# Attention values on four column tiles of 32, with the row sums on tiles of their own

**Trace summary.** How to read it: one execution, slowest core, us unless ns; L and a number is a source line. 1 busy time by engine, 2 the same in 40 slices (tenths; PEclk the granted TensorE clock), 3 DMA queues, 4 the chain that set the end, 5 groups by cost and what they waited for, 6 DMA issues and landing times.

```text
span 3831.0 us, 37814 instructions; the slowest of 8 cores (3813.6 to 3831.0 us)
## 1 busy us (share of the span) xinstructions
PE 2952.5 (77%) x12324; PEld 929.8 (24%) x12324; DVE 1411.7 (37%) x1953; ACT 2398.2 (63%) x2675; POOL 107.7 (3%) x201
## 2 busy tenths in 40 slices
PE   0377749998888898889888888888988871576665
PEld 0133314222222222222222222222222210232222
DVE  3466664222143224232233233323223332545454
ACT  3400000799889798888898988878988860233333
POOL 1000100000000000000000000000000001000000
PEclk9999979999999999999999999999999985898888
DMA  7512223200000100100101010010010016041321
GB/s 174 167 44 49 52 43 61 41 10 5 25 29 17 43 17 30 33 24 26 35 23 31 13 39 30 21 39 17 29 34 27 19 58 131 12 110 55 91 75 66
DMA packets 173274, 176.57 MB, mean 46 GB/s; under 512 B 112656, under 2 KB 137232, under 8 KB 173088
## 3 DMA queue, kind: packets, MB, share of 16 engines
q1 hardware_dynamic: 145792, 100.71, 10.7%
q0 software_dynamic: 22688, 65.07, 6.3%
q10 hardware_dynamic: 4608, 8.39, 0.6%
HBM read 96.49 MB, written 67.14 MB: 43 GB/s over the span
## 4 chain that ended last, share of the span: by engine, by line
PE 61%; DVE 19%; issue 7%; ACT 5%; DVEq 3%; DMA 3%; SPq 1%; ACTq 1%; POOL 0%; POOLq 0%
PE ps_o L550 25%; PE ps_sc L540 16%; DVE stage L960 10%; PE ps_sc L478 6%; PE ps_k L647 3%; PE ps_w L579 3%; PE ps_sc L528 3%; PE ps_wo L636 2%; PE ps_bcj L567 2%; ACT exp_sb L718 1%; DMA wk_sb<-wk 1%; DVE sq_sb L840 1%; DVE stage L955 1%; DVE xrT_sb L999 1%; DVE xkT_sb L1003 1%
## 5 line engine op out<-in xcount | busy, mean ns | idle before, releaser
L718 ACT ACTIVATE exp_sb<-ps_sc,bias_cols 128x1024 bf16<-128x1024 f32 x2048 | 2089.9, 1165 | 453.3 <-PE ps_sc L540 441.3
L550 PE MATMUL ps_o<-exp_sb,v_sb 128*65 128x512 bf16 x4096 | 1301.7, 401 | 28.0 <-DVE stage L955 24.6
L540 PE MATMUL ps_sc<-qtc_sb,kT_sb 64*128 64x512 bf16 x4096 | 821.2, 391 | 129.8 <-ACT exp_sb L718 35.0
L955 DVE COPY stage<-ps_o 65x512 f32<-65x512 f32 x128 | 82.2, 682 | 1439.6 <-PE ps_o L550 1439.6
L540 PEld LDWEIGHTS ps_sc<-qtc_sb,kT_sb 64*128 64x128 bf16 x4096 | 242.7, 93 | 1059.4 <-issue 1059.4
L550 PEld LDWEIGHTS ps_o<-exp_sb,v_sb 128*65 128x65 bf16 x4096 | 294.2, 111 | 545.5 <-issue 538.3
L960 DVE RECIPROCAL stage<-stage 1x512 f32<-1x512 f32 x112 | 367.1, 3315 | 5.5 <-issue 0.4
L636 PE MATMUL ps_wo<-wrt_sb,xrT_sb 128*128 128x512 bf16 x512 | 127.8, 411 | 137.2 <-DVE xkT_sb L1005 83.7
L689 ACT ACTIVATE nmag_sb<-prod_sb 1x8 f32<-1x8 f32 x1 | 0.2, 209 | 370.3 <-DVE prod_sb L852 370.3
L661 PE MATMUL ps_wo<-wvt_sb,kact_sb 128*128 128x512 bf16 x512 | 133.9, 425 | 110.3 <-DVE gg_sb L1025 98.1
L579 PE MATMUL ps_w<-wo_sb,at_sb 128*128 128x512 bf16 x512 | 145.6, 436 | 77.2 <-DVE wo_sb L897 69.7
(11 more groups left out here) (113 smaller groups left out, 1611.8 us busy)
## 6 DMA issues: line engine op xcount, KB each, us to landing
x_sb<-x SPq DMA_DIRECT2D x64, 512.0 KB, 5.0
x_h<-x1r_sb POOLq DMA_DIRECT2D x32, 512.0 KB, 3.0
x1c_sb<-x_h POOLq DMA_DIRECT2D x8, 2048.0 KB, 14.6
out<-ob_sb SPq DMA_DIRECT2D x8, 2048.0 KB, 8.4
xa_h<-xa_sb ACTq DMA_DIRECT2D x32, 256.0 KB, 5.0
qt_h<-qstage POOLq DMA_DIRECT2D x64, 128.0 KB, 2.1
qtc_sb<-qt_h SPq DMA_DIRECT2D x16, 512.0 KB, 5.4
attn_h<-attnb SPq DMA_DIRECT2D x128, 64.0 KB, 2.2
```

The costliest lines, as they stand in the source:

```text
L540: mm = e.matmul(ps_sc[:, (bp + r2) * 512:(bp + r2 + 1) * 512], kT_sb[lo:lo + 64, pj * S + kt * 128:pj * S + (kt + 1) * 128], qtc_sb[lo:lo ...
L550: mm = e.matmul(ps_o[r2][0:65, :], v_sb[:, kt * HW + hh * 65:kt * HW + hh * 65 + 65], exp_sb[:, eo + r2 * 512:eo + r2 * 512 + 512], start= ...
L718: e.activation(exp_sb[:, eo:eo + 1024], ps_sc[:, bp * 512:(bp + 2) * 512], AF.Exp, bias=bias_cols[:, pj:pj + 1], scale=0.125).then_inc(s_e ...
L955: e.tensor_copy(stage_sb[si][0:65, :], ps_o[r2][0:65, :]).then_inc(s_aev, 1)
```

**Timings so far.**

| | before |
|---|---|
| time, median of 3 runs | 3953.04 us (3837.53 to 4010.35) |
| the profiled execution: time | 3832.67 us |
| its span, slowest core | 3831.0 us (all cores 3813.6 to 3831.0) |
| TensorE busy / weight loads | 2952.5 us (77%) / 929.8 us (24%) |
| ScalarE busy | 2398.2 us (63%) |
| VectorE busy | 1411.7 us (37%) |
| granted TensorE clock, the 8 cores | 0.927 to 0.931 |

**Computes.**

```python
def attn(x):
    x = layernorm(x)
    q, k, v = heads(x @ Wq), heads(x @ Wk), heads(x @ Wv)
    scores = einsum('bhqd,bhkd->bhqk', q, k) / 8
    out = einsum('bhqk,bhkd->bhqd', softmax(scores), v)
    return merge_heads(out) @ Wo
def ffn(x):                    # x_prev: x shifted by one token
    r = sigmoid((mu_r * x + (1 - mu_r) * x_prev) @ W_r.T)
    k = (mu_k * x + (1 - mu_k) * x_prev) @ W_k.T
    return r * (square(relu(k)) @ W_v.T)
x = x + layernorm(attn(x))
x = x + layernorm(ffn(layernorm(x)))
```

**Change tried.** The v matrix loses its column of ones (64 columns a head). The values of a pair become four matmuls of 32 columns, each on a column tile of its own (`tile_position=(0, 32*j)`), all into one bank: tiles 0 and 2 hold the first head, tiles 1 and 3 the second. The columns of Wv and the rows of Wo are reordered on the host so that a pair's columns lie as (first half of head 0, first half of head 1, second halves). The row sums come from matmuls with a 128x32 block of ones on the same four column positions into the second bank, once for two steps: tiles 0 and 1 take the even step, tiles 2 and 3 the odd one. Each sum so stands on 32 partitions already, and the broadcast matmuls go. VectorE copies the even sums and both halves of the values, adds the odd sums, takes one reciprocal of 64x512 and multiplies; it releases the banks (`s_aev`) behind the addition. The ScalarE reciprocal at the end of a block goes. The ring of exponentials grows from 3 to 4 steps, and ScalarE no longer waits for the previous pair's last values.

```diff
-HW = H * 65
+HW = H * 64
-        exp_sb = Pc(nc.sbuf_tensor("exp_sb", [128, 3072], BF16))
+        exp_sb = Pc(nc.sbuf_tensor("exp_sb", [128, 4096], BF16))
             def values(pj, kt):
-                eo = (kt % 3) * 1024
-                for r2 in range(2):
-                    hh = 2 * pj + r2
-                    mm = e.matmul(ps_o[r2][0:65, :],
-                                  v_sb[:, kt * HW + hh * 65:kt * HW + hh * 65 + 65],
-                                  exp_sb[:, eo + r2 * 512:eo + r2 * 512 + 512],
-                                  start=(kt == 0), stop=(kt == KT - 1))
+                eo = (kt % 4) * 1024
+                for j in range(4):
+                    e.matmul(ps_o[0][32 * j:32 * j + 32, :],
+                             v_sb[:, kt * HW + pj * 128 + 32 * j:kt * HW + pj * 128 + 32 * j + 32],
+                             exp_sb[:, eo + (j % 2) * 512:eo + (j % 2) * 512 + 512],
+                             start=(kt == 0), stop=(kt == KT - 1), tile_position=(0, 32 * j))
+
+            def sums(kt):
+
+                for j in range(4):
+                    eo = ((kt + j // 2) % 4) * 1024 + (j % 2) * 512
+                    mm = e.matmul(ps_o[1][32 * j:32 * j + 32, :], onesw[:, 0:32],
+                                  exp_sb[:, eo:eo + 512],
+                                  start=(kt == 0), stop=(kt == KT - 2), tile_position=(0, 32 * j))
                 return mm
 
             def values_tail(idx):
                 for kt in (KT - 2, KT - 1):
                     e.wait_ge(s_exp, idx * KT + kt + 1)
-                    values(idx % NP, kt).then_inc(s_mm2, 1)
-
-            def sums_broadcast(idx):
-...
+                    values(idx % NP, kt)
+                sums(KT - 2).then_inc(s_mm2, 1)
...
                         if kt == 8:
-                            if pj > 0:
-                                sums_broadcast(idx - 1)
...
                         if kt == 2 and idx >= 1:
-                            e.wait_ge(s_aev, 2 * idx)
+                            e.wait_ge(s_aev, idx)
                         if kt >= 2:
                             values(pj, kt - 2)
+                        if kt >= 3 and kt % 2 == 1:
+                            sums(kt - 3)
...
                 values_tail(last)
-                sums_broadcast(last)
...
                         e.wait_ge(s_sct, idx * KT + kt + 1)
-                        if kt < 2 and idx >= 1:
-                            e.wait_ge(s_mm2, 2 * idx - 1 + kt)
...
-                    if pj == NP - 1:
-                        e.wait_ge(s_aev, 2 * (idx + 1))
...
-                            e.activation(stage_sb[si][64:65, :], stage_sb[si][64:65, :], AF.Ln)
...
-            e.memset(v_sb[:], 1.0)
...
-                    e.wait_ge(s_mm2, 2 * (idx + 1))
-                    for r2 in range(2):
-                        si = (idx % 2) * 2 + r2
-                        e.tensor_copy(stage_sb[si][0:65, :], ps_o[r2][0:65, :]).then_inc(s_aev, 1)
-                    e.drain()
-                    if pj < NP - 1:
-                        for r2 in range(2):
-                            si = (idx % 2) * 2 + r2
-                            e.reciprocal(stage_sb[si][64:65, :], stage_sb[si][64:65, :]).then_inc(s_rec, 1)
-                    e.wait_ge(s_bct, 2 * (idx + 1))
+                    e.wait_ge(s_mm2, idx + 1)
+                    if idx >= 1:
+                        e.wait_ge(s_amu, 2 * idx)
+                    e.tensor_copy(rec_sb[0:64, :], ps_o[1][0:64, :])
+                    for lh in range(2):
+                        e.tensor_copy(pv_sb[lh][0:64, :], ps_o[0][64 * lh:64 * lh + 64, :])
+                    e.drain()
+                    e.tensor_tensor(rec_sb[0:64, :], rec_sb[0:64, :], ps_o[1][64:128, :],
+                                    ALU.add).then_inc(s_aev, 1)
+                    e.drain()
+                    e.reciprocal(rec_sb[0:64, :], rec_sb[0:64, :]).then_inc(s_rec, 1)
+                    e.drain()
...
+                    for lh in range(2):
+                        e.tensor_tensor(attnb_sb[lh][0:64, :], pv_sb[lh][0:64, :], rec_sb[0:64, :],
                                         ALU.mult).then_inc(s_amu, 1)
...
+    pair = lambda a: a.reshape(D, NP, 2, 2, 32).transpose(0, 1, 3, 2, 4).reshape(D, D)
```

More of the change, by code:

```diff
@@ L106, in build_nc @@
         s_rec = sem("s_rec")
-        s_bct = sem("s_bct")
         s_amu = sem("s_amu")
@@ L138, in build_nc @@
         ones128b = P(nc.sbuf_tensor("ones128b", [128, 1], BF16))
-        ones128f = P(nc.sbuf_tensor("ones128f", [128, 64], F32))
+        onesw = P(nc.sbuf_tensor("onesw", [128, 64], BF16))
         bias_cols = P(nc.sbuf_tensor("bias_cols", [128, NP], F32))
@@ L142, in build_nc @@
         muk_sb = P(nc.sbuf_tensor("muk_sb", [128, CT], F32))
-        stage_sb = [P(nc.sbuf_tensor(f"stage{i}", [128, 512], F32)) for i in range(4)]
-        attnb_sb = [P(nc.sbuf_tensor(f"attnb{i}", [64, 512], BF16)) for i in range(2)]
+        pv_sb = [P(nc.sbuf_tensor(f"pv{i}", [128, 512], F32)) for i in range(2)]
+        rec_sb = P(nc.sbuf_tensor("rec_sb", [128, 512], F32))
+        attnb_sb = [P(nc.sbuf_tensor(f"attnb{i}", [128, 512], BF16)) for i in range(2)]
         qm_sb = P(nc.sbuf_tensor("qm_sb", [1, 2 * NP * QC], F32))
@@ L170, in build_nc @@
         ps_bcj = Pc(nc.psum_tensor("ps_bcj", [128, 512], F32))
-        ps_bc = [ps_bcj[0:64, :], ps_bcj[64:128, :]]
         ps_w3 = Pc(nc.psum_tensor("ps_w3", [128, 512], F32))
@@ L340, in run_sync @@
                     e.wait_ge(s_amu, 2 * (idx + 1))
-                    for r2 in range(2):
-                        hg = 2 * pj + r2
-                        e.dma_start(out=attn_hbm[hg * 64:(hg + 1) * 64, qc * 512:(qc + 1) * 512],
-                                    in_=attnb_sb[r2][:]).then_inc(d_attn[idx % 2], 16)
+                    for lh in range(2):
+                        r0 = pj * 128 + lh * 64
+                        e.dma_start(out=attn_hbm[r0:r0 + 64, qc * 512:(qc + 1) * 512],
+                                    in_=attnb_sb[lh][0:64, :]).then_inc(d_attn[idx % 2], 16)
                 if qc >= 1:
@@ L428, in run_gpsimd @@
             e.wait_ge(s_amu, 2 * NIDX)
-            e.wait_ge(s_mm2, 2 * NIDX)
+            e.wait_ge(s_mm2, NIDX)
             e.wait_ge(s_wot, 2 * NTI)
@@ L558, in values_tail @@
                     e.wait_ge(s_exp, idx * KT + kt + 1)
-                    values(idx % NP, kt).then_inc(s_mm2, 1)
-            def sums_broadcast(idx):
-                e.wait_ge(s_rec, 2 * (idx + 1))
-                if idx >= 1:
-                    e.wait_ge(s_amu, 2 * idx)
-                for r2 in range(2):
-                    si = (idx % 2) * 2 + r2
-                    e.matmul(ps_bc[r2], ones128f[64:65, :], stage_sb[si][64:65, :],
-                             start=True, stop=True, tile_position=(64, 64 * r2)).then_inc(s_bct, 1)
+                    values(idx % NP, kt)
+                sums(KT - 2).then_inc(s_mm2, 1)
             def out_proj(ti, ec):
@@ L784, in run_vector @@
             e.memset(ones128b[:], 1.0)
-            e.memset(ones128f[:], 1.0)
+            e.memset(onesw[:], 1.0)
             e.memset(ceps2_sb[:], EPS * EPS)
@@ L882, in run_vector @@
                         e.wait_ge(s_pjt, nuse + 1)
[L883 to L888, removed]
+                        v0 = (ch * 4 + it) * HW + ec * 512
+                        e.tensor_tensor(v_sb[:, v0:v0 + 512], ps_sc[:, b * 512:(b + 1) * 512],
+                                        bvb_sb[:, ec * 512:(ec + 1) * 512], ALU.add).then_inc(s_pjv, 1)
                         nuse += 1
@@ L951, in run_vector @@
                         first_stats(t)
-                    e.wait_ge(s_mm2, 2 * (idx + 1))
-                    for r2 in range(2):
-                        si = (idx % 2) * 2 + r2
-                        e.tensor_copy(stage_sb[si][0:65, :], ps_o[r2][0:65, :]).then_inc(s_aev, 1)
-                    e.drain()
-                    if pj < NP - 1:
-                        for r2 in range(2):
-                            si = (idx % 2) * 2 + r2
-                            e.reciprocal(stage_sb[si][64:65, :], stage_sb[si][64:65, :]).then_inc(s_rec, 1)
-                    e.wait_ge(s_bct, 2 * (idx + 1))
+                    e.wait_ge(s_mm2, idx + 1)
[4 more added lines that the diff above has]
+                        e.tensor_copy(pv_sb[lh][0:64, :], ps_o[0][64 * lh:64 * lh + 64, :])
+                    e.drain()
+                    e.tensor_tensor(rec_sb[0:64, :], rec_sb[0:64, :], ps_o[1][64:128, :],
[3 more added lines that the diff above has]
+                    e.drain()
                     if idx >= 1:
                         e.wait_ge(d_attn[(idx - 1) % 2], 32 * ((idx - 1) // 2 + 1))
-                    for r2 in range(2):
-                        si = (idx % 2) * 2 + r2
-                        e.tensor_tensor(attnb_sb[r2][:], stage_sb[si][0:64, :], ps_bc[r2],
+                    for lh in range(2):
```

(4 more changed lines are left out.)

**Effect.** The edit saved 1.1% of the run time.

| | before | after |
|---|---|---|
| time, median | 3895.36 us (4 runs, 3837.53 to 4010.35) | 3795.64 us (4 runs, 3794.49 to 3798.47) |
| ratio to before | | 0.9892 (95% interval 0.9868 to 0.9916) |
| span, slowest core | 3831.0 us | 3796.8 us |
| granted TensorE clock, the 8 cores | 0.927 to 0.931 | 0.914 to 0.918 |
| TensorE busy | 2952.5 us (77%) | 2686.8 us (71%) |

The change made the kernel 1.1% faster, about 41 us.

A forecast was written before the change was run, and what follows sets the result against it. Attention's 2,048 key steps were taken as bound by ScalarE, 1.01 us each. Terms of -118, +88 and -30 us gave -60 us, 3,773 us from the profiled execution, put at 3,790 us for the higher median; range 3,690 to 3,950.

The forecast's parts named there:

- a median before of 3,953 us: Starting time: the median of before lies above the profiled execution, so the forecast went from 3,773 to 3,790 us.
- Cheaper matmuls inside the step bring nothing: Attention's key steps: ScalarE takes 1.01 us a step and TensorE less, so cheaper matmuls there give nothing.
- The four column tiles run together: Value and sum matmuls: if tiles overlap, values about 0.3 us, sums 0.15, with scores 0.77 us a step, under 1.01.
- The strongest way to the other side: Tiles overlap only two by two: 1.16 us a step, +307 us, about 4,100 us; slower by over 2%: 0.25.
- The broadcast's removal gains 118 us, 2.1 us in each of 56 pairs: Eighth step: without TensorE's reciprocal wait and broadcasts, ScalarE idles about 2.1 us less, 56 times: -118 us.
- The later release costs 88 us, 1.4 us in each of 63 pairs: Next pair's values wait for VectorE's three copies and addition, about 1.4 us later, idling ScalarE 63 times: +88 us.
- The block boundaries gain 30 us: Eight block boundaries: the ScalarE reciprocal chain goes, estimated at -30 us.
- Nothing ahead of attention: Before attention: the prediction held no term for this part of the kernel.
- The sum, -60 us, and 3,790 us: Whole kernel: net -60 us, 3,773 us from the profiled execution, put at 3,790 us because the median before lies higher.

**Why the prediction was right in most of its mechanism and wrong in its sum.**

The main cause of the measured outcome: the change took the broadcasts of the reciprocals off TensorE's path, which with the shorter work on VectorE was worth 132 us of ScalarE's idle time, and gave 110 us of it back, because VectorE now makes three copies and an addition before it releases the banks that the next pair's values need. With the release put behind the two value copies (the row sums in alternating banks), and nothing else changed, the kernel took 0.9587 of the time before instead of 0.9892, and ScalarE's idle time at the start of the pairs fell from 113.6 to 13.5 us. With the broadcasts alone left out of the kernel before (and with them the division), it took 3,692.76 us, 145 us less than the 3,838 us of that kernel.

Three steps of the prediction failed. It let a median before of 3,953 us stand as the time to beat, 115 us too long; it counted 30 us at the block boundaries, which gave 4.6; and it left out the slower clock behind TensorE's new wait (about 37 us lost) and the fill of v with ones (about 15 us gained).

- *Cheaper matmuls inside the step bring nothing.* Right. ScalarE takes 1.01 us a step before and after. Values and sums are twelve matmuls in two steps where the values were four, and they occupy TensorE for 0.87 us instead of 1.12; TensorE merely idles more between them.
- *The four column tiles run together.* Right: four records of 0.39 us fill 0.40 us, in the stretch read, and the next four start 0.22 us later. The strongest way to the other side, tiles that overlap only two by two, did not happen. The Trainium skill's page "TensorE: Matmul & The Clock Gate", section "Measured speedup vs the span model", gives 2.38 times for three column tiles of 32 with 512 columns. By the spacing of the starts, four tiles take here 0.22 us, about what one matmul of the output projection takes (eight in 1.89 us, with records of 0.38 us), so nearly four times; that is an estimate, and not measured the page's way.
- *The broadcast's removal gains 118 us, 2.1 us in each of 56 pairs.* The size came out, 132 us, in part by luck. The broadcasts themselves were worth 112 us. In 29 of the 56 pairs the granted clock fell to half behind them, so the 1.92 us of idle time that the prediction read at one pair, and from which it took 2.1, held a slower clock that it did not name. The other 20 us came at the 21 pairs with an output projection, where VectorE, with one reciprocal of 3.3 us instead of two, empties the projection's bank sooner; the prediction had put that reciprocal off the path.
- *The later release costs 88 us, 1.4 us in each of 63 pairs.* Right in the mechanism, short by 22 us. Where the clock held, a joint cost 1.32 us more than before; but only the 56 joints within a block count, about 74 us. What was missing is that TensorE, having stood 2.30 us, went on at half its clock (granted 0.51 for some 3 us) at 50 of them, which cost ScalarE another 0.75 us each, about 37 us.
- *The block boundaries gain 30 us.* This step failed: they gained 4.6 us. ScalarE's reciprocal chain did go, but the second half of the output projection waits for VectorE to empty its bank, and VectorE takes that up only behind the pair's copies, reciprocal and products, 8.69 us of waiting. With that copy moved ahead of them the boundaries' idle time fell from 88.0 to 26.1 us, and the kernel took 0.9738 of the time before instead of 0.9892.
- *Nothing ahead of attention.* An omission: the fill of v with ones, 27.79 us on VectorE, was on the path to the value projection. Put back, it costs about 15 us, a good third of the whole measured gain.
- *The sum, -60 us, and 3,790 us.* That the time came out at 3,795.64 us is luck. The terms in attention came to -23 us, the omitted fill to about -15 us. And the step from the profiled execution (3,832.67 us) toward the median before (3,953 us) was wrong: that median is not the time to compare with, which is about 3,838 us, so that the forecast, read against the stated median, promised 4% where 1.1% came.

The Trainium skill's page "TensorEngine Tiling (Array Packing)", section "PSUM Bottleneck", warns that after a fourfold speedup of TensorE the copy out of PSUM "may become bottleneck". In this trace the copy out does set the joint of two pairs, 2.9 us for both banks, but not because the tiles are fast: four VectorE instructions stand ahead of the release where there were two.

**What to carry to other kernels.**

When work moves from the engine at the joint to the one that empties its banks, count what that engine does before it releases them, not only what the first one saves: here 132 us were saved and 110 us given back, and a second bank (free since the broadcasts went) was all it took to keep them. Release each bank behind its own last reader, and read an in-order engine's queue for work that was ready long before its turn, as the output copy at the block's end was. Ask of a wait also what the waiting engine's clock does afterwards. And settle first which time before the forecast is to be compared with.

**What the runs showed of the hardware.**

- A wait of TensorE of 2.30 us was followed at 50 of 56 joints by about 3 us at a granted clock of 0.51, with score records of 0.61 us instead of 0.39. In the kernel before, a wait of about 1.07 us and the broadcasts were followed by such a stretch in 29 of 56 pairs; behind its wait of 0.44 us, and behind one of 0.94 us with the values released early, no joint showed one. Over attention the granted clock was 0.96, 0.94 and 0.98 in the kernel before, the changed one and the one with the early release.
- The row sums on column tiles cost nothing that could be seen: their four matmuls for two steps lie within TensorE's idle time, and their weight loads (97 ns each for 32 columns, against 104 to 107 ns for 128) run under the value matmuls.
- A reciprocal on VectorE took 3315 ns for 1x512 and 3345 ns for 64x512: 63 more rows cost next to nothing.
- Filling 33,280 bf16 elements a partition took VectorE 27.79 us, 0.84 ns an element.
